# Dense feed-forward parts: weight turnings placed between the filling items, more units begun early, and the second spread sent behind the first

## The diff under test

The turnings become one step for each chunk, placed before four successive fill items. Layer 0 begins 3 units early in place of 2, layer 3 begins 2 in place of 1, and the ring of hidden tiles grows from 10 to 14 and from 7 to 11. The room comes from putting the rows `wT` into the second slot of `W` in these two layers. The spread of group 1 is issued only after that of group 0 has landed. In the main loop up to four early items are weighed ahead of each up item (before: one), and all down items but two are then done (before: at most two at a time).

```diff
-    def rows_dve(self, e):
+    def row_dve(self, e, c):
         k, t, E = self.k, self.tag, self.E
-        for c in range(NC):
-            e.wait_ge(*k.summed[t, "rows", c])
-            e.copy(self.wT[0:E, ch(c)], self.Mb[1][0:E, :]).then_inc(*k.made_v.up((t, "rows", c)))
+        e.wait_ge(*k.summed[t, "rows", c])
+        e.copy(self.wT[0:E, ch(c)], self.Mb[1][0:E, :]).then_inc(*k.made_v.up((t, "rows", c)))
...
-        super().__init__(k, "route0", 0, A, x, 8, A.get(T, 8))
         self.W = A.ring(2, T)
+        super().__init__(k, "route0", 0, A, x, 8, self.W.items[1])
...
         for i, uc in enumerate(fill):
-            if i == rows_at:
-                self.order.append(("rows", 0, 0))
+            if 0 <= i - rows_at < NC:
+                self.order.append(("rows", 0, i - rows_at))
             self.order.append(("fill", *uc))
...
-        if rows_at >= len(fill):
-            self.order.append(("rows", 0, 0))
...
-            if first:
-                self.order.append(("weigh", *first[0]))
+            for uc in first[:4]:
+                self.order.append(("weigh", *uc))
                 pend.append(first.pop(0))
             self.order.append(("up", u, c))
             pend.append((u, c))
-            m = 2
-            while len(pend) > 2 and m:
+            while len(pend) > 2:
                 self.order.append(("down", *pend.pop(0)))
-                m -= 1
...
-    def rows_pe(self, e):
+    def row_pe(self, e, c):
         k, r = self.k, self.route
         E = r.E
         e.wait_ge(*k.made_v[r.tag, "weights"])
-        for c in range(NC):
-            e.wait_ge(*k.made_v[r.tag, "rows", c - 1])
-            for i in range(4):
-                ins = e.transpose(r.Mb[1][0:E, tile(i)], r.w[:, (4 * c + i) * E:(4 * c + i) * E + E], k.cst("id"))
-            ins.then_inc(*k.summed.up((r.tag, "rows", c)))
+        e.wait_ge(*k.made_v[r.tag, "rows", c - 1])
+        for i in range(4):
+            ins = e.transpose(r.Mb[1][0:E, tile(i)], r.w[:, (4 * c + i) * E:(4 * c + i) * E + E], k.cst("id"))
+        ins.then_inc(*k.summed.up((r.tag, "rows", c)))
...
         for g, rows in enumerate(self.groups):
+            if g == 1:
+                e.wait_ge(*self.spread[0][0])
...
-        return before + [Experts(k, 0, A, r, hT, 10, units, [], 2, 8, ACT.Silu, True)]
+        return before + [Experts(k, 0, A, r, hT, 14, units, [], 3, 7, ACT.Silu, True)]
...
-        return before + [Experts(k, 2, A, Routing2(k, A, k.lnT), k.lnT, 0, units, range(32, 36), 0, 10, ACT.Gelu, False, "b1")]
+        return before + [Experts(k, 2, A, Routing2(k, A, k.lnT), k.lnT, 0, units, range(32, 36), 0, 9, ACT.Gelu, False, "b1")]
...
-    return before + [Experts(k, 3, A, Routing3(k, A, k.lnT), k.lnT, 7, units, range(16, 18), 1, 12, ACT.Silu, True)]
+    return before + [Experts(k, 3, A, Routing3(k, A, k.lnT), k.lnT, 11, units, range(16, 18), 2, 10, ACT.Silu, True)]
```

More of the change, by code:

```diff
@@ L3193, in __init__ @@
     def __init__(self, k, A, x):
-        super().__init__(k, "route3", 3, A, x, 16, A.get(T, 16))
         self.W = A.ring(2, T)
+        super().__init__(k, "route3", 3, A, x, 16, self.W.items[1])
         self.s, self.gs, self.gq, self.pm = A.get(256), A.get(64), A.get(64), A.get(64)
@@ L3388, in pe @@
             elif what == "rows":
-                self.rows_pe(e)
+                self.row_pe(e, c)
             elif what == "fill":
@@ L3461, in dve @@
             elif what == "rows":
-                self.route.rows_dve(e)
+                self.route.row_dve(e, c)
             elif what == "up" and self.gated:
```

## What the kernel has to compute

```python
logits = x_flat @ router_w.T
scores = sigmoid(logits)                       # 16 experts, 4 kept, in 2 of 4 groups
combine = (one_hot(topk_idx, E) * tw[..., None]).sum(1)
h = einsum('td,edf->etf', x, gate_w)
u = einsum('td,edf->etf', x, up_w)
y = einsum('etf,efd->etd', silu(h) * u, down_w)
routed = einsum('etd,te->td', y, combine)
sh = silu(x @ sh_gate_w) * (x @ sh_up_w) @ sh_down_w
return routed + sh
```

## Where the time went without the edit

| | before |
|---|---|
| median of 3 runs | 3156.63 us (3143.51 to 3161.05) |
| profiled execution | 3160.24 us, span 3158.4 us |
| TensorE busy | 2763.7 us, 88% |
| VectorE, ScalarE, GpSimd busy | 52%, 37%, 37% |
| spread of one row (1 MB), issue to landing, median | 4.7 us |
| layer 0: weights ready, first turning, store, first spread issued | 633.7, 638.7, 644.3, 646.7 us |
| layer 2: the same | 2048.9, 2057.2, 2063.2, 2065.6 us |
| layer 3: the same | 2991.7, 2998.0, 3003.6, 3006.2 us |

### One profiled run, no edit

One profiled execution on the slowest core, in us unless ns is written; L12 is line 12 of the kernel. 1 busy time (PEld: TensorE's weight loads), 2 busy tenths in 40 slices (PEclk: granted clock), 3 DMA queues, 4 the chain that ended last, 5 costly groups with the idle time before them and its releaser, 6 DMA issues. The chain is left out here.

```text
span 3158.4 us, 39502 instructions
## 1 busy us (share of the span) xinstructions
PE 2763.7 (88%) x15392; PEld 1562.1 (49%) x15392; DVE 1644.6 (52%) x3016; ACT 1162.8 (37%) x2373; POOL 1160.3 (37%) x1101
## 2 busy tenths in 40 slices
PE   6999998889979998577788888899978999997889
PEld 3444454656644444245556556556533333334556
DVE  3444444523347761158677778412256766765623
ACT  1233232322316670032155556234433334332422
POOL 2322311165531100047454444058713443442255
PEclk8899998899979997889888999799979999998999
DMA  2000001021100002026322222211000000001032
GB/s 91 1 1 1 1 1 70 1 68 40 54 38 1 1 1 85 14 69 167 97 69 71 61 58 55 93 41 54 14 0 1 1 0 1 1 1 45 1 122 107
DMA packets 32605, 126.25 MB, mean 40 GB/s; under 512 B 9249, under 2 KB 12066, under 8 KB 25858
## 3 DMA queue, kind: packets, MB, share of 16 engines
q1 hardware_dynamic: 30882, 120.58, 11.7%
q0 software_dynamic: 1536, 3.15, 0.4%
HBM read 105.82 MB, written 16.78 MB: 39 GB/s over the span
## 5 line engine op out<-in xcount | busy, mean ns | idle before, releaser
L306 PE MATMUL ps<-parts 128*128 128x512 f32 (+7 forms) x5400 | 1210.6, 439 | 89.1 <-DVE fw_sb L336 39.4
L306 PEld LDWEIGHTS ps<-parts 128*128 128x128 f32 (+3 forms) x5400 | 651.7, 191 | 621.2 <-issue 338.3
L316 ACT ACTIVATE work<-ps 128x512 f32<-128x512 f32 (+6 forms) x898 | 487.1, 569 | 878.9 <-PE ps L306 772.4
L320 POOL TENSOR_TENSOR work<-work 128x512 f32<-128x512 f32 (+1 forms) x404 | 500.7, 1241 | 609.7 <-ACT work L316 389.4
L336 DVE TENSOR_REDUCE fw_sb<-ps 128x2 f32<-128x1024 f32 (+3 forms) x384 | 415.1, 1086 | 276.8 <-PE ps L306 275.7
L306 PE MATMUL ps<-work,fw_sb 128*128 128x512 f32 (+1 forms) x832 | 383.9, 557 | 18.0 <-POOL work L320 15.7
L306 PE MATMUL ps<-work 128*32 128x256 f32 (+5 forms) x2396 | 366.7, 422 | 35.7 <-DMA work<-work 27.3
L316 ACT ACTIVATE fw_sb<-ps 128x512 f32<-128x512 f32 (+5 forms) x394 | 204.6, 536 | 314.1 <-PE ps L306 271.7
L320 DVE TENSOR_TENSOR work<-work,ps 128x512 f32<-128x512 f32 (+1 forms) x204 | 127.0, 622 | 275.0 <-POOL work L320 270.5
L310 PE MATMUL ps<-wc_sb,fw_sb 128*128 128x128 f32 x1128 | 208.1, 298 | 36.5 <-DVE work L357 11.7
L306 PEld LDWEIGHTS ps<-work 128*32 128x32 f32 (+2 forms) x2396 | 139.9, 138 | 196.1 <-issue 133.4
(11 more groups left out here) (142 smaller groups left out, 3142.5 us busy)
## 6 DMA issues: line engine op xcount, KB each, us to landing
work<-scr_w SPq DMA_DIRECT2D x32, 1024.0 KB, 4.7
work<-scr_places SPq DMA_DIRECT2D x64, 256.0 KB, 3.9
work<-scr_sk SPq DMA_DIRECT2D x64, 128.0 KB, 2.6
scr_sp<-wr_sb SPq DMA_DIRECT2D x64, 128.0 KB, 2.2
fw_sb<-in_f SPq DMA_DIRECT2D x1, 6528.0 KB, 18.0
fw_sb<-in_f SPq DMA_DIRECT2D x1, 5376.0 KB, 15.6
fw_sb<-in_f SPq DMA_DIRECT2D x1, 4608.0 KB, 17.9
work<-scr_w SPq DMA_DIRECT2D x8, 512.0 KB, 6.4
```

The costliest lines, as they stand in the source:

```text
L306: return self.e.matmul(o, l, r, start=start, stop=stop) if self.e else Unwritten()
L316: return self.e.activation(o, i, f, bias=bias, scale=scale)
L320: return self.e.tensor_tensor(o, a, b, op) if self.e else Unwritten()
```

## A guess before measuring

The prediction took the program as bound by TensorE. About 3 us in layer 2, 3 us net in layer 3 and 0 to 1 us in layer 0 made about 6.5 us, from 3156 to 3150 us, range 3139 to 3161.

## Timing with the edit

New time over old: 0.9966, so close to no change.

The changed kernel took 3146.91 us (median of 20 runs, 3137.32 to 3162.17), the kernel before 3156.46 us (20 runs, 3143.51 to 3175.93). The ratio is 0.9966, with a 95% interval of 0.9951 to 0.9981. It is faster by a third of a per cent, some 10 us, within the half per cent that was forecast as no change, and the median lies in the predicted range. Every ratio here is taken over all runs of both kernels; it need not equal the ratio of the two medians.

What follows compares the result with a forecast made beforehand.

Steps and rivals of the forecast that it cites:

- four more fill items: Layer 3: four more fill items at 1.83 us cover most of TensorE's 6.18 us wait for the first weighing.
- The sum: Whole program: about 6.5 us gained, 0.2%, no change by the half-per-cent bound; chance of within 0.5% was 0.84.
- The waits at the turnings: After each chunk TensorE waits 0.77 us for VectorE's copy, about 2.4 us in a layer.
- Layer 2: about 3 us forecast: Layer 2: fill items between the turnings remove the waits and the slow pass behind them, about 3 us.
- Layer 3: 3 us net forecast: Layer 3: earlier turnings and store and a mostly covered wait, less what is given back, net gain 3 us.
- the store about 2.5 us earlier: Layer 3: the turnings can start some 5 us earlier, the store about 2.5 us earlier.
- a wait of about 5 us for the spread of the third group: Layer 3: GpSimd stands about 5 us for a 4.7 us spread, ahead of the items of unit 1.
- Layer 0: 0 to 1 us forecast: Layer 0: the wait was 7.14 us; net gain taken as 0 to 1 us.
- The store was forecast about 1 us later: Layer 0: turnings start only one item earlier and are stretched by fill items, so the store comes about 1 us later.
- GpSimd's four sums would end behind the landing: Layer 0: GpSimd's sums, 4.97 us, follow twelve products in place of eight and end near 655 us, behind the landing.
- The way to slower: Both gated layers: weighing in fours leaves TensorE idle and at low clock 5 us more, 3166 us; slower by over 0.5%: 0.04.

## Review

### Why the prediction held in its number, and where its terms failed

**The main cause.** The gain is made by the weight turnings that stand between the fill items, and not by the units begun early. With the turnings split and nothing else changed the kernel took 3144.87 us, 0.9959 of the kernel before (0.994 to 0.9979), as much as the whole change (0.9966). With everything but the split turnings (early units, weighing in fours, second spread behind the first) it took 1.0028 and, measured again, 1.0027 of it. TensorE's idle time in the three layers, from the first fill item of each, says the same: 26.49 and 24.97 us before (two traces), 19.11 and 18.32 us with the whole change, 18.86 us with the turnings alone, 23.81 and 23.22 us with everything but the split turnings. The prediction named both parts; it gave the turnings about 3 us in layer 2, and in layer 3 counted on an earlier store together with four more fill items that would cover the wait for the first spread.

**The sum.** 6.5 us were forecast, to 3150 us. Measured were 3146.91 us, 9.5 us under the median before, 10.7 us by the ratio (3156.46 x 0.0034). The three layers, from their first fill item, were shorter by 10.5 us (702.5 to 692.1, means of two traces each): 7.0 us of TensorE's idle time and 3.5 us of its busy time. "Within half a per cent" was right. The terms were not all of the right size. The waits at the turnings were forecast as about 2.4 us in a layer (0.84, 0.77 and 0.77 us), but counted as a gain in layer 2 alone; three layers hold 7.1 us of them, close to the idle time that went.

**Layer 2: about 3 us forecast, 6.1 us measured** (means 243.3 and 237.2). The mechanism was right, the term was half of what was measured. TensorE's idle time fell from 3.63 and 3.62 us to 1.31 and 1.33 us: these 2.3 us are, to a tenth, the three waits. The other 3.8 us are busy time: the same 730 matmul records took 239.15 and 240.28 us before and 235.88 us in both traces after. That is the clock. Over the first 64 us of the layer the granted clock was 0.89 before and 0.95 after, and the low passes before (1.91 us for two records in place of 1.02, at the 1.2 GHz level) stood right behind the stop-and-go of the turnings. The forecast had priced the waits and one slow pass. The clock there isn't bound to the turnings alone, though: the two runs with the early units and the turnings in one block did the same work in layer 2, with 3.62 and 3.63 us idle, and were busy for 236.24 and for 239.21 us, the run with the split turnings alone for 237.28 us. So how much of the 3.8 us is the change's own stays open. The Trainium skill, "TensorE: Matmul & The Clock Gate", part 1, calls the number of slow matmuls that a kernel begins with run-variable. No run here counts those; what these two traces show is a difference of 3.0 us of busy time for the same work in the middle of a program.

**Layer 3: 3 us net forecast, 1.9 us measured.** The step "the store about 2.5 us earlier" was close: 3.2 us against the first fill item. The step that failed is that the four more fill items bring more than they cost. The split turnings alone made this layer 4.5 us shorter, with the store 4.0 us earlier and the wait for the spread left in place (5.36 us); the early units took 2.6 us of that back. The cause was named in the forecast, a wait of about 5 us for the spread of the third group, which can't be issued before the items of unit 0 are weighed. It was mis-sized: it measured 7.05 us on GpSimd and 6.88 us on TensorE (6.25 and 6.11 us in the second trace), since this spread took 7.0 and 6.2 us from issue to weighing and not 4.7 us. So the first wait was covered (6.18 us to 1.03 us) and one that was longer put in. With all eight early items weighed ahead of the first up item the wait went and the layer took 176.44 us, 7.4 us less than with the change: the early units pay there once the order of the weighing is changed. The whole program's time (0.9965 against 0.9969) can't show it. That the layer's net came within about 1 us of the forecast is in part luck, as the gain came from the turnings alone.

**Layer 0: 0 to 1 us forecast, 2.5 us measured** (means 273.5 and 271.1). The step that failed is that the turnings' waits were left out of this layer's sum. TensorE's idle time fell from 11.30 and 10.58 us to 8.09 and 8.10 us, 2.8 us, of which the three waits at the turnings are 2.4 us; its busy time rose by 0.4 us. The store was forecast about 1 us later; against the first fill item it came 22.17 us behind it, before 22.84 and 21.70 us (the two traces), so no such shift is to be seen. That GpSimd's four sums would end behind the landing, so that the weighing and not the spread bounds TensorE, held: GpSimd went from the sums into the weighing without idle time. TensorE's wait there was 6.49 us in both traces after, and 7.14 and 6.44 us before, so nothing is gained at it. The early units gave no net gain here either: the split turnings alone took 271.31 us, the whole change 270.74 and 271.37 us. The whole change had 1.4 us less idle time, as its fill items reach behind all four turnings, and was busy for 0.9 and 1.5 us more.

**The way to slower** was forecast as 3166 us, from waits and a low clock in both gated layers. The whole change didn't go there. The early units without the split turnings did, with 3163.86 and 3168.12 us, but not for that reason: layers 0 and 3 were within 2.1 us of before. The three layers together were even 4.4 and 1.4 us shorter, so the loss must stand in stages whose code is as before. The four stages behind layer 0's part, the attention of layer 1 among them, took 450.10 and 452.35 us in place of 447.31 and 447.50 us. What is left of the loss can't be placed by these traces: one unchanged stage further on, the attention of layer 3, took 569.85 and 559.38 us in two traces of the same kernel before, and 568.66 and 572.87 us here. Where it goes is open.

### What to carry to other kernels

A helper step that hands work from TensorE to VectorE and back (turn, copy, turn) is worth splitting and putting between items that need neither: here this took the waits away and brought forward the store that hangs on its end. Before work is begun early to cover a wait, follow the ring slot that this work holds: here the first item behind it needed the slot of the work that was begun early, and the covered wait came back some 12 us later, as long as it was or longer. The order in which GpSimd took the items decided that: with one number changed in that order layer 3 was 7.4 us shorter. To see what a change does in a stage, compare the idle time of the engine that bounds it, and not only the stage's length: in layer 2 the idle time came again to 0.01 us in four traces with the turnings in one block, while the busy time for the same matmuls moved by 4.0 us.

### What the runs showed of the hardware that was not expected

The granted clock of an unchanged stage differed with what ran ahead of it, and did so again in the next execution. The attention of layer 1 took 282.66 and 282.71 us behind the old feed-forward part (granted clock 0.92), 280.85, 279.62, 279.74 and 279.61 us in the four traces of the three kernels with split turnings (0.93 to 0.94), and 285.93 and 286.28 us behind the early units with the turnings in one block (0.91 and 0.90). But its unchanged neighbours moved the other way. These are the normalisation ahead of it, the normalisation behind it and the cross part that follows (start:end, length, then as the first line names them); first before, then after:

```profile
core 0: us, PE busy (x) PEld busy (x) DVE busy (x) ACT busy (x) POOL busy (x), PEclk, DMA share, GB/s
895.82:910.17 14.35, 12.32 (x72) 10.16 (x72) 7.19 (x13) 4.08 (x6) 1.89 (x1) 0.88 0.54 209
1192.83:1207.12 14.29, 12.36 (x72) 10.17 (x72) 7.19 (x13) 4.07 (x6) 0.00 (x0) 0.88 0.99 409
1207.12:1343.13 136.01, 97.16 (x242) 42.24 (x242) 18.77 (x38) 7.51 (x11) 0.00 (x0) 0.79 0.05 15
```

```profile
890.23:905.88 15.65, 13.62 (x72) 11.46 (x72) 7.19 (x13) 4.08 (x6) 1.89 (x1) 0.78 0.51 192
1186.73:1202.32 15.59, 13.65 (x72) 11.46 (x72) 7.18 (x13) 4.08 (x6) 0.00 (x0) 0.78 1.00 412
1202.32:1339.76 137.44, 98.54 (x242) 43.23 (x242) 18.77 (x38) 7.51 (x11) 0.00 (x0) 0.78 0.04 10
```

Together these four stages took 447.31 and 447.50 us before and 448.73 to 449.53 us in the four traces with split turnings. So the 2.4 us that the attention seems to give are no part of the gain. And a change of 10 us in this program can't be read from one trace of the whole: the attention of layer 3, also unchanged, moved by 10.5 us between two traces of the same kernel.

Issuing the second spread only after the first had landed did not bring the first one in sooner. In layer 3 the first took 4.71 us from its issue to the weighing with the second issued close behind it (3006.15 to 3010.86; 4.96 and 4.29 us in the other two such traces), and 4.83 us alone (3000.30 to 3005.13; 4.74 us in the second trace).
